# A graph network in four layers: four of VectorE's waits for its own last instruction become drains of its pipeline

### What is the reference?

```python
# EdgeConv
h = relu(concatenate([x[dst], x[src] - x[dst]], -1) @ W1 + b1)
out = segment_max(h @ W2 + b2, dst)
# attention, 4 heads of 16
a = (kw * qw).sum(-1) * rel_pri[:, etype].T / sqrt_d
amax = segment_max(a, dst)
ex = exp(a - amax[dst])
denom = segment_sum(ex, dst)
alpha = ex / denom[dst]
h = segment_sum(m * alpha[:, :, None], dst)
return typed_linear(h.reshape(n, 64), Wa, ntype)
```

### What was edited?

In pass b the wait for the copy into `cur` goes, and a drain of VectorE's pipeline is put ahead of the wait for the gathered rows; it stands behind the running maximum. In pass d the waits for the product (`d_pr`), for the reduction and the shifted previous maximum (`d_ar`, `d_mp`), and for the new maximum (`d_m`) are drains, and the last three semaphores are no longer raised. The wait for `d_q` stays.

```diff
@@ -1442,8 +1442,8 @@
                     begin(tp, k).then_inc(b_a, 1)
                     if back:
                         run_max(*back)
+                    v.drain()
                     gathered(v, 0, t, k)
-                    v.wait_ge(b_a, n + 1)
                     if not (first and k < 2):
                         v.wait_ge(b_tr, n - 1)
                     TT(ub[(tp + k) % 2][:], cur[:], gat[:, k, :, 0:F], ALU.add).then_inc(b_u, 1)
@@ -1671,7 +1671,6 @@
                         weigh(*back)
                     if not (first and k == 0):
                         v.wait_ge(d_pr, n)
-                        v.wait_ge(d_ar, n)
                     v.nop(nofuse=True)
                     begin(tp, k).then_inc(d_q, 1)
                     if back:
@@ -1681,18 +1680,15 @@
                     TT(pr[:], gat[:, k, :, 0:F], cur[:], ALU.mult).then_inc(d_pr, 1)
                     if back:
                         accumulate(*back)
-                    v.wait_ge(d_pr, n + 1)
+                    v.drain()
                     if not (first and k == 0):
                         v.wait_ge(d_dm, n * 2)
-                    v.tensor_reduce(ar[:], pr[:].rearrange("p s (h d) -> p s h d", h=H), AX, ALU.add
-                                    ).then_inc(d_ar, 1)
-                    TT(mp[:], before3(tp, k, first)[:, :, :, HR], spread(pn[tp][:, :, k], H), ALU.add
-                       ).then_inc(d_mp, 1)
-                    v.wait_ge(d_ar, n + 1)
-                    v.wait_ge(d_mp, n + 1)
+                    v.tensor_reduce(ar[:], pr[:].rearrange("p s (h d) -> p s h d", h=H), AX, ALU.add)
+                    TT(mp[:], before3(tp, k, first)[:, :, :, HR], spread(pn[tp][:, :, k], H), ALU.add)
+                    v.drain()
                     mx = rows3(tp)[:, :, k, :, HR]
-                    TT(mx, mp[:], ar[:], ALU.max).then_inc(d_m, 1)
-                    v.wait_ge(d_m, n + 1)
+                    TT(mx, mp[:], ar[:], ALU.max)
+                    v.drain()
                     if not (first and k < 2):
                         v.wait_ge(d_ex, n * 2 - 2)
                     TT(dm[q][:, 0], mp[:], mx, ALU.subtract).then_inc(d_dm, 1)
```

### What did one profiled run look like?

How to read it: one execution, slowest core, us unless ns; L and a number is a source line. 1 busy time by engine, 2 the same in 40 slices (tenths; PEclk the granted TensorE clock), 3 DMA queues, 4 the chain that set the end, 5 groups by cost and what they waited for, 6 DMA issues and landing times.

```text
span 19466.8 us, 125968 instructions
## 1 busy us (share of the span) xinstructions
PE 4697.5 (24%) x20806; PEld 3701.2 (19%) x20806; DVE 7133.1 (37%) x16320; ACT 1013.6 (5%) x4397; POOL 13129.8 (67%) x13050
## 2 busy tenths in 40 slices
PE   3221222121666666666510000000032000000002
PEld 2100000000565665665410000000021000000001
DVE  5444444443343433433331111111123444444444
ACT  0000000000000000000000000000021000000000
POOL 4666666666666666666657777777755666666664
PEclk7555555555555555555555555555566555555555
DMA  2222222221333333333211111111123333333332
GB/s 71 78 68 67 69 69 67 70 68 54 90 93 92 93 92 93 93 92 91 69 41 47 47 47 47 47 46 46 47 91 117 97 95 95 94 94 94 96 95 54
DMA packets 1464730, 1467.46 MB, mean 75 GB/s; under 512 B 727134, under 2 KB 1226293, under 8 KB 1464536
## 3 DMA queue, kind: packets, MB, share of 16 engines
q1 hardware_dynamic: 1029704, 830.45, 14.1%
q0 software_dynamic: 416960, 533.81, 11.5%
q10 hardware_dynamic: 18000, 102.41, 1.3%
HBM read 863.04 MB, written 602.69 MB: 75 GB/s over the span
## 4 chain that ended last, share of the span: by engine, by line
issue 44%; another core or an unknown queue 18%; DVE 17%; PE 9%; POOL 5%; DVEq 3%; DMA 2%; ACT 1%; POOLq 0%; ACTq 0%; SPq 0%
POOL gat L643 5%; PE pair L1011 3%; DVE oh_lo L1294 2%; DVE prod L1306 2%; DVE oh_hi L1296 2%; DVE cur L1391 1%; PE bank L1000 1%; DVE ag_idx L1310 1%; PE bank L1002 1%; DVE ar L1687 1%; PE bank L988 1%; DMA gat<-tab_t,gi 1%; DVE run_sb L1694 1%; DVE ta L1655 1%
## 5 line engine op out<-in xcount | busy, mean ns | idle before, releaser
L600 POOL DMA_INDIRECT perm<-at,ag_idx x3125 | 3141.7, 1005 | 1569.7 <-issue 927.7
L643 POOL DMA_INDIRECT gat<-tab_b,gi x3125 | 3124.9, 1000 | 1581.6 <-issue 999.9
L643 POOL DMA_INDIRECT gat<-tab_x,gi x3125 | 3303.2, 1057 | 1191.2 <-issue 1188.2
L643 POOL DMA_INDIRECT gat<-tab_t,gi x3125 | 3029.4, 969 | 1415.5 <-issue 905.6
L1032 PE MATMUL pair<-ident,tails 128*64 128x128 f32 (+1 forms) x20 | 4.9, 421 | 8841.4 <-DVE tails L1474 4466.5
L1011 PE MATMUL pair<-blk,ohb 128*128 128x65 f32 x7500 | 1766.9, 422 | 10.8 <-DVE ohb L1416 10.6
L1032 PEld LDWEIGHTS pair<-ident,tails 128*64 128x64 f32 (+1 forms) x20 | 3.1, 169 | 8843.1 <-DVE tails L1474 4467.3
L1584 DVE TENSOR_TENSOR run_sb<-p,gat 128x320 f32<-128x320 f32 x625 | 314.4, 503 | 3705.3 <-DMA gat<-tab_x,gi 3700.2
L1011 PEld LDWEIGHTS pair<-blk,ohb 128*128 128x128 f32 x7500 | 1646.3, 329 | 87.2 <-DVE ohb L1416 13.5
L961 PE MATMUL bank<-oh_s,lo_bf 128*128 128x490 bf16 x625 | 368.3, 589 | 3202.1 <-DVE prod L1306 2598.2
L1290 DVE TENSOR_TENSOR oh_s<-iota_bf,st_sh 128x490 bf16<-128x490 bf16 x625 | 417.5, 668 | 1759.3 <-remote 1385.5
(11 more groups left out here) (283 smaller groups left out, 9812.2 us busy)
## 6 DMA issues: line engine op xcount, KB each, us to landing
edge<-start_rows SPq DMA_DIRECT2D x250, 800.0 KB
run<-run_sb SPq DMA_DIRECT2D x250, 800.0 KB
blk<-perm SPq DMA_DIRECT2D x750, 165.0 KB
run<-run_sb SPq DMA_DIRECT2D x125, 900.0 KB
at<-in_edge_attr SPq DMA_DIRECT2D x625, 160.0 KB
start_rows<-zeros ACTq DMA_DIRECT2D x125, 800.0 KB
tab_t<-trow SPq DMA_DIRECT2D x98, 512.0 KB
perm<-at,ag_idx POOLq DMA_INDIRECT x3125
```

Of the source, the lines that this page charges most:

```text
L600: pool.indirect_dma_start(perm_d, rows(perm_d, ag_idx[tp][:, k, s:s + 1]), at[tp][:, s, k, :], None).then_inc(a_sc[tp], 16)
L643: pool.indirect_dma_start(gat[:, k, s, 0:width], None, table, rows(table, gi[tp][:, s, k:k + 1])).then_inc(g_in[k], 16)
```

### What were the times without the change?

| | |
|---|---|
| median of 3 runs | 19470.03 us (19464.97 to 19482.88) |
| profiled execution | 19468.65 us, span 19466.8 us |
| GpSimd (POOL) busy | 13129.8 us (67%) |
| VectorE (DVE) busy | 7133.1 us (37%) |
| TensorE busy | 4697.5 us (24%) |
| ScalarE busy | 1013.6 us (5%) |
| granted TensorE clock | 0.514 |

### Did it help?

The edit hardly moved the run time (+0.38%).

The changed kernel takes 19545.27 us (median of 9 runs, 19510.06 to 19587.55) against 19469.47 us (10 runs). The ratio is 1.0038, 95% interval 1.0027 to 1.0049: slower by 76 us, where 210 us less was forecast. A second set of runs of the same two kernels gave 1.0043 (1.0029 to 1.0057).

A forecast was written before the change was run, and what follows sets the result against it. GpSimd's gathers were taken to bound both changed places; 19470 us less 300 spared in the attention pass plus 90 for slower gathers, with 0 for EdgeConv, gave 19260 us, between 19050 and 19480 us.

The forecast's parts named there:

- GpSimd bounds the pass, and waits 510 us in it for VectorE: Attention pass: GpSimd, issuing 3125 gathers, idles 510 us beside its own issue, all that this pass can win.
- A rare slow wait costs 1 to 4 us; a drain needs no semaphore and costs 0.1 us, so most of the 612 us of stalls go and GpSimd is spared 300 us: Attention pass: VectorE up to 1.0 us faster per 7.1 us step, sparing GpSimd about 300 of its 510 us.
- A drain costs what a wait costs: Changed waits: a drain was expected to cost about 0.1 us, like the usual wait of VectorE for its own instruction.
- 90 us given back by slower gathers: Attention pass: 90 us lost again, since gathers take 1057 ns against 969 in the neighbouring pass, where GpSimd hardly waits.
- In EdgeConv the drain also waits for the running maximum; I count 0: EdgeConv: GpSimd waits mostly for TensorE, and the drain also waits for the running maximum; counted as 0 us.
- The way to the other side: Drains stall too, and EdgeConv's delays TensorE's input 0.1 us in each of 625 steps: about 19530 us; slower had chance 0.14.

The follow-up runs named there:

- added wait: The kernel before, plus a wait for VectorE's accumulation ahead of the attention pass's reduction, no drain: 19664.10 us (ratio 1.0005), in a second set 19451.49 us (0.9997).
- the redundant waits removed: The kernel before, less two already met waits and their no-operation ahead of the copy into cur in the attention pass: 19454.31 us, ratio 0.9992.

### Why was the prediction wrong?

**The measured outcome and its main cause.** The change made the kernel 0.38% slower (19545.27 against 19469.47 us). The main cause is the drains of the attention pass, which alone cost 0.17% and 0.29% in two sets of runs, while they saved nothing: VectorE's idle time in that pass stayed as it was (2435 and 2434 us). They cost it together with the one ahead of the reduction: with that one turned back into the wait for the product, the loss was 0.12% (0.03 to 0.21), and the attention pass took 4447 us as before (4445), where the whole change has 4502 in one profile and 4484 in another. The other two, ahead of the maximum and of the difference, then cost nothing that shows. What is left lies in EdgeConv, 22 us longer with its drain; alone that drain gave 0.06% (-0.03 to 0.15), which is not clear of noise. Why drains cost time is not shown.

**"GpSimd bounds the pass, and waits 510 us in it for VectorE": right.** The pass is as long as GpSimd's gathers, busy and idle, and 510 us of that idle time are not GpSimd's own issue. Of the extra 57 us, 36 are busy time and 21 idle time of GpSimd.

**"A rare slow wait costs 1 to 4 us; a drain needs no semaphore and costs 0.1 us, so most of the 612 us of stalls go and GpSimd is spared 300 us": this step failed.** The three places held 612 us of VectorE's idle time and hold 693 us with drains, and GpSimd was spared 23 us (510 to 487). The stalls are not late semaphores: they are stretches in which VectorE's sequencer takes 0.70 us, or a multiple, for each instruction, drains and register instructions too. With drains in place one such stretch has records of 0.70, 0.70, 0.70, 0.71 and 1.39 us, two of them register instructions that otherwise take 0.04. Before the change, in 113 of the 169 long idle times ahead of the maximum the last two instructions of the sequencer start a whole number of times 0.70 us apart; for the other third it is not shown. I read a stall's place, always ahead of an instruction with a wait, as its cause. The row said only "remote" or "issue" for most of it (353 us ahead of the maximum, of which 63 were put down to the instruction that it waited for), and that was the warning. The copy, whose own order the change leaves alone, has 122 us of idle time more (58 to 180). The estimate of 300 us saved was a guess at a share of 510, with no row under it.

**"A drain costs what a wait costs": wrong in two ways.** It waits for everything in the pipeline. The wait for the product let the reduction start during the accumulation, 0.83 us after the product; the drain made it 1.08 us. The prediction saw this for EdgeConv, where the drain waits for the running maximum, and overlooked it in the attention pass, where it delays the reduction by 0.25 us a step. But this order is not what costs most of the time: the same order made by a semaphore gave ratios of 1.0005 (0.9996 to 1.0014) and 0.9997 (0.9987 to 1.0007), against 1.0029 (1.0018 to 1.0039) for the drains beside the latter. In single profiles its pass was 23 us longer on one chip and 5 us shorter on another. The drain is also an instruction of its own in a sequencer that at times needs 0.70 us for one: the loop went from 192 to 212 records of VectorE. Two no-operations per step, which order nothing new, cost 0.13% (0.04 to 0.22). That is the evidence that an instruction in itself can cost; it is not shown that it is what the drains cost.

The Trainium skill, VectorE: DVE Perf Modes, § The DRAIN you can't avoid, reports a chain of copies that took the same time with a semaphore behind each and behind the last only. By that rule nothing was to be gained by dropping this kernel's own semaphores. The runs agree as far as they go, though none leaves these waits out without a drain: with two drains in place of the waits for the reduction, the shifted maximum and the new maximum the pass took 4447 us against 4445.

**"90 us given back by slower gathers": the size and the reason were wrong.** The gathers did get slower, 36 us in the attention pass (969 to 981 ns) and 56 us in EdgeConv (1000 to 1018 ns), and not because GpSimd waited less: its idle time rose by 21 us in the first and fell by 35 us in the second, which is why EdgeConv lost only 22 us. They run into VectorE's operations: a gather that meets none takes 944 ns in both kernels, and what the others take beyond that sums to 79 us before and 115 after. The added wait slowed them by as much (3068 us) and lost no time, so less idle time elsewhere made up for it.

**"In EdgeConv the drain also waits for the running maximum; I count 0": nearly right.** That pass lost 22 us with its drain, and the drain alone cost 13 us of 19651, not clear of noise.

**The way to the other side** was named: drains stall as well, and the time is 19530 us. That drains stall as well is right, and slower was given too small a chance. That 19530 us is within 16 us of the measured time is luck: its 60 us were a delay of TensorE's input in EdgeConv, a pass that lost 22 us and that alone gave 13 us, not clear of noise, while the attention pass lost 57.

**What stays open.** Why a stretch at 0.70 us per instruction begins; such stretches do not stand at one place of the loop. How many sequencer records last 0.70 us does not tell the time: with the redundant waits removed they fell from 522 to 84, and the pass kept its 4445 us. That count does not tell the stalls either: the long idle times ahead of the maximum were still 350 us there (312 before).

Also why three drains cost and two do not. One rival fits about as well as the place of the drain and was not tested: the number of VectorE's records per iteration of the attention loop. With 180 of them the time was 0.9992 of before, with 192 it is before, with 202 (the added wait) 0.9997 and 1.0005, with 204 (the no-operations) 1.0013, with 212 (the three drains) 1.0017 and 1.0029. Turning the drain ahead of the reduction back also went from 212 to 202, so turning back another one might have done the same. It would not be the length of the loop alone, since EdgeConv's has 238 records and few of 0.70 us. Neither the drain ahead of the reduction alone, nor the other two turned back in its place, nor a drain between the product and the accumulation was run.

VectorE's idle time outside the product's was 1426 and 1391 us with the whole change, 1351 and 1347 with the three drains, 1295 before, 1278 with the first drain put back and 1198 with the order by a semaphore (1286 in its run on a slower chip). The two no-operations, whose pass is 29 us longer, have 1305, so this describes the times roughly and explains nothing.

### What carries over to other kernels?

Idle time ahead of an instruction with a wait is not the wait's until the row names the instruction waited for; look at what the sequencer's own records last and when they start, and whether the stalls move when waits do. A drain in place of a wait on one result also waits for every later operation in the pipeline, and it can add an instruction to the loop. Here two drains behind short operations cost nothing that showed and gained nothing, and three cost 0.17 to 0.29%. So expect no gain from the exchange, and measure it. When one engine's idle time falls at a place, add up all its places in the stage before believing it.

### What did the runs show of the hardware?

A gather of GpSimd that starts while VectorE runs one of its large two-input operations takes longer: it ends about 0.8 us after that operation does, unless its usual time already reaches that far. In the attention pass of the kernel before, the 768 gathers that met no VectorE operation took 944 ns on the mean, 962 at most. The 574 that began in the weighing, the copy or the decay took 1066 ns; after the change such gathers took 1104 ns, with the added wait 1131. The 325 that began in the reduction, which is as long but has one input, took 944 ns. The timeline of the kernel after:

```profile
16013.29 0.49 DVE L1648 TENSOR_TENSOR wm<-gat,wm 128x320 f32<-128x320 f32 x1 [0.41 <-issue]
16013.37 1.23 POOL L643 DMA_INDIRECT gat<-tab_t,gi  x1 [0.30 <-issue]
16013.70 0.51 DVE L1391 COPY_PREDICATED cur<-pn,edge 128x320 f32<-128x320 int32 x1
```

The operation ends at 13.78, the gather at 14.60, 0.82 us later. So moving VectorE's work by 0.25 us changes how long GpSimd's instructions take. The Trainium skill, VectorE: DVE Perf Modes, § Two Vector instructions with no wait between them, says that VectorE's second read interface to SBUF is shared with GpSimd; the trace agrees in that gathers are held by two-input operations (1066 ns) and not by the reduction (944 ns), but no run took the second input away.

A drain is recorded with 0.83, 0.55 and 0.20 us at its three places of the attention pass (medians of 625), most of which VectorE spends on the operations still running; the gap that it leaves ahead of the next operation is 0.15 to 0.17 us in an undisturbed step.
